# A decoder layer on one core: its loops written out, the value products cut into eight steps, and every attention step placed anew

## The chip, the cores and the metric

The kernel runs on one core of a Trainium2 chip. The metric is the device time of one execution in microseconds (us); less is better. Engines are named as the profile names them: PE (TensorE), ACT (ScalarE), DVE (VectorE), POOL (GpSimd) and SP (SyncE, which here only issues transfers).

## The reference

A post-norm decoder layer over 64 batch elements of 128 tokens, width 128, all in float32:

```
x = layernorm(x + self_attention(x))     16 heads of 8, in chunks of 16 tokens, once over
                                         neighbouring tokens and once over every third token
x = layernorm(x + cross_attention(x, ctx))   77 context tokens of width 96, one head of 128
x = layernorm(x + ffn(x))                8 experts, 128 -> 512 -> 128, silu(gate) * up,
                                         each weighted by a product of two softmaxes
```

## The kernel before, in words

The batch is cut into 16 groups (G) of T = 4 batch elements, so 512 tokens each. The feed-forward part (FFN) of group f = g-1 and the attention of group g run side by side. An iteration has 32 chunks (NCH), one for each quarter of each of the 8 experts. In a chunk n PE has three places: place 0 is the gate product of chunk n, place 1 its up product, place 2 the down product of chunk n-3. Each is a call of `three`, three matmuls 128x128 by 512 columns on the high and low parts of the operands. ACT takes silu of the gate and rounds the hidden values to their high part, DVE multiplies by up, POOL makes the low part `hL`.

The attention of the next group is cut into named steps. The table `AT` gives, for each engine, the chunk and the place (n, place) at which a step is issued; `walk` calls first the FFN part of that place and then the attention steps that stand there. Every engine runs in order; between engines only semaphores order the work. A step put later on an engine is therefore queued behind more FFN work, and a step put early can hold that engine until what it waits for is there. In the first group there is no FFN; instead the 24 pieces of weights are loaded by SP, rounded by ACT and split by POOL, one at the end of each n.

The steps that the change and the prediction touch:

- `av`, the value products of self attention: 272 calls of `matmul` for a group (64 rows, 32 columns of weights, 10 to 16 columns of data), which the profile shows as 544 weight loads and 544 matmuls. Before, they are four steps (p, phase) of two batch elements each, in two blocks: (0,0) and (0,1) at chunk 11 place 2, (1,0) and (1,1) at chunk 13 place 0. A phase waits for the phase before it through `av_done`.
- What feeds them: `exps` (ACT, exponentials of one half), `rs` (DVE, sums), `nm` (POOL, scaling), `tr` (DVE, transposition, which gives `pt_ready`), and `vd` (SP, the values copied to `Vst` through DRAM). What takes their result: `oc` (ACT), `ot` (DVE), `wo` (PE).
- `xs0`, `xs1`: the next group's tokens scaled by expert weight, handed over to the next iteration's FFN.

Group 0 (attention only), group 1, and the last FFN are written out. Groups 2 to 15 are one loop on each engine (`Fori(2, G)`; SP's ends one earlier), so that each engine takes 13 jumps back (SP 12).

Of the kernel before, what the change touches and what calls it, by code (L numbers as in the profile page):

```python
# [28 lines left out]
ACT = mybir.ActivationFunctionType  # L29
# [5 lines left out]
P = 128  # L35
HEADS, HD = 16, 8
CHUNK, DIL = 16, 3
QUAD = 4
NQ = HEADS // QUAD
BLK = 2 * CHUNK  # L40
PADT = 144
NLOC, NATR = 4, 5
# [38 lines left out]
PAIR = {name: n % 2 for n, name in enumerate(JOBS)}  # L81
DONE_AT = {name: n // 2 + 1 for n, name in enumerate(JOBS)}
DONE_PER = len(JOBS) // 2
PARTS = ((NLOC + DIL, 0, 0), (NLOC + DIL, 1, 1), (NBLK - 1, 2, 1))
# [4 lines left out]
def atrous_half(r):  # L89

    return list(range(DIL * BLK + r, P, DIL))
# [10 lines left out]


AT = {
# [18 lines left out]


def steps_of(engine):
# [13 lines left out]
def build_decoder(nc, x, ctx, cst, WqT, WkT, WvT, WoT, bq, bk, bv, bo, Wxq, Wxk, Wxv, bxq, bxk, bxv,  # L139
                  w_router, w_gating, w_gate, w_up, w_down, out):  # L140
    B, L, D = x.shape
    _, LC, DC = ctx.shape
    E, _, F = w_gate.shape
    G = B // T
# [8 lines left out]
    with ExitStack() as stack:  # L153
# [6 lines left out]
        def sem(name):  # L160
# [36 lines left out]
        rows, ones = yo[0:1, 0:2, :].rearrange("p b d -> p (b d)"), yo[0:1, 2, :]  # L197
# [8 lines left out]
        Pt = late[:, :].rearrange("p (b j v w k) -> p b j v w k", b=T, j=NBLK, v=2, w=2)  # L206
# [6 lines left out]
        Vcol = Vst[:, :, :, :, :].rearrange("p j b y (d x) -> p b j x (y d)", x=QUAD)  # L213
# [30 lines left out]
        cw = sb("cw", [P, T, E])  # L244
# [11 lines left out]
        pair_done = [sem("pair_done0"), sem("pair_done1")]  # L256
        xT_ready, q_ready, k_ready, xb_ready = sem("xT_ready"), sem("q_ready"), sem("k_ready"), sem("xb_ready")
        qbd_ready, qlast_ready, vS_ready = sem("qbd_ready"), sem("qlast_ready"), sem("vS_ready")
        vloc_in, vatr_in, av_open, av_done, sc_done, pad_ready = (sem(n) for n in (
            "vloc_in", "vatr_in", "av_open", "av_done", "sc_done", "pad_ready"))  # L260
# [48 lines left out]
        def _(sp):  # L309
# [75 lines left out]
                         Vst[0:PADT // DIL - BLK, 0, :, :, :].rearrange("p b y c -> p b (y c)")).then_inc(loc_out, 16)  # L385
            walk("SP", None, run_att(0, first=True))
            walk("SP", no_ffn, run_att(1))
            with sp.Fori(2, G - 1) as i:
                walk("SP", no_ffn, run_att(i, before=i - 2))
            walk("SP", no_ffn, run_att(G - 1, last=True, before=G - 3))  # L390
            store(G - 2)
# [5 lines left out]
        def _(pe):  # L397
            nc_pe = nc.tensor
# [15 lines left out]
            def run_att(g, first=False):  # L414
# [15 lines left out]
                def step(name, args):  # L430
                    if name == "xt":
# [3 lines left out]
                        t = pair[PAIR["xt"]]  # L435
# [6 lines left out]
                    elif name == "qk":  # L442
# [4 lines left out]
                        t = pair[PAIR["qk"]]  # L447
# [3 lines left out]
                    elif name == "sc":  # L451
                        b, = args
# [28 lines left out]
                        ins.then_inc(pair_done[PAIR["vn"]], 1)  # L481
                    elif name == "av":

                        p, phase = args
                        t = pair[PAIR["av"]]
                        if phase == 0:
                            pe.wait_ge(pt_ready, 2 * g + p + 1)
                        if p or phase:
                            pe.wait_ge(av_done, 3 * g + 2 * p + phase)
                        if p == 0 and phase == 0:  # L490
                            pe.wait_ge(vloc_in, 16 * LOC_DMAS * (g + 1))
                            pe.wait_ge(vatr_in, 16 * ATR_DMAS * (g + 1))
                            pe.wait_ge(s_ready, 3 * g + 2)
                        pe.sem_inc(av_open, 1)
                        for b in range(2 * p, 2 * p + 2):
                            local = [(phase, j, BLK * j + CHUNK * phase, 1, CHUNK) for j in range(NLOC)]
                            s = 1 - phase
                            far = [(s, NLOC + r, r + DIL * CHUNK * s, DIL, CHUNK) for r in range(DIL)]
                            for j, r, half in PARTS:
                                if half == s:  # L500
                                    far.append((s, j, DIL * BLK + r, DIL, len(atrous_half(r))))
                            for n in range(max(len(local), len(far))):
                                for x in range(QUAD):
                                    for bank, blocks in ((0, local), (1, far)):
                                        if n < len(blocks):
                                            s, j, at, step_, k = blocks[n]
                                            rows = slice(CHUNK * QUAD * s, CHUNK * QUAD * (s + 1))
                                            at += b * P
                                            ins = nc_pe.matmul(  # L509
                                                t[BLK * x:BLK * (x + 1), bank, at:at + step_ * (k - 1) + 1:step_],  # L510
                                                Vcol[rows, b, j, x], Pt[rows, b, j, x // 2, x % 2, 0:k],
                                                start=True, stop=True)
                        ins.then_inc(pair_done[PAIR["av"]] if p and phase else av_done, 1)
                    elif name == "kv":
                        pe.wait_ge(ctxT_ready, g + 1)
                        pe.wait_ge(s_ready, 3 * g + 3)
# [125 lines left out]
            walk("PE", None, run_att(0, first=True))  # L642
            pe.wait_ge(piece_lo, PIECES)
            walk("PE", run_ffn(0, None, 1), run_att(1))
            with pe.Fori(2, G) as i:
                walk("PE", run_ffn(i - 1, i - 2, i), run_att(i))
            walk("PE", run_ffn(G - 1, G - 2, None), None)
            for n in range(NCH - 3, NCH):
# [5 lines left out]
        def _(act):  # L654
# [171 lines left out]
            walk("ACT", None, run_att(0, first=True))  # L826
            tokens_high(0, first=True)
            walk("ACT", run_ffn(0, None, 1), run_att(1))
            with act.Fori(2, G) as i:
                walk("ACT", run_ffn(i - 1, i - 2, i), run_att(i))  # L830
            walk("ACT", run_ffn(G - 1, G - 2, None), None)
            high(G - 1, NCH - 1)
# [5 lines left out]
        def _(dve):  # L838
# [185 lines left out]
            links[0] = 0  # L1024
            walk("DVE", run_ffn(0, None, 1), run_att(1))
            links[0] = 0
            with dve.Fori(2, G) as i:
                links[0] = 0
                walk("DVE", run_ffn(i - 1, i - 2, i), run_att(i))
            walk("DVE", run_ffn(G - 1, G - 2, None), None)  # L1030
# [4 lines left out]
        def _(pool):  # L1035
# [105 lines left out]

            walk("POOL", None, run_att(0, first=True))
            walk("POOL", run_ffn(0, None, 1), run_att(1))
            with pool.Fori(2, G) as i:
                walk("POOL", run_ffn(i - 1, i - 2, i), run_att(i))
            walk("POOL", run_ffn(G - 1, G - 2, None), None)
            low(G - 1, NCH - 1)
# [25 lines left out]
```

## Time and profile before

| | |
|---|---|
| median of 3 runs | 1716.54 us (1716.38 to 1716.7) |
| profiled execution, its own time | 1724.91 us |
| its span, first to last instruction | 1723.1 us |
| PE busy, share of the span | 1576.3 us, 91% |
| ACT, DVE, POOL busy | 61%, 50%, 65% |
| mean granted clock of PE | 0.943 |
| start of the first FFN product | 98.5 us |
| last FFN product | 1712.6 us |

How to read it: a matmul's duration in the profile is its time in the pipeline, so consecutive matmuls overlap; what one costs is the distance between two starts. A count such as x144 merges matmuls that follow each other. Idle time in brackets is that of PE ahead of the row, with what the profile takes to have ended it; "issue" means that nothing it shows was waited for. The granted clock is a share of 2.4 GHz.

### The profile page before, as it was taken

To read this page: it belongs to the slowest core of one execution; us is meant where nothing else is said; L and a number is where in the kernel's file an instruction comes from. 1 tells how busy PE (TensorE), PEld (TensorE's weight loads), DVE (VectorE), ACT (ScalarE), POOL (GpSimd) and SP (SyncE) were. 2 spreads that over 40 slices of the span, in tenths; PEclk is the share of its full clock that TensorE was granted. 3 is DMA by queue.
4 is the path that set the end of the run, shared out by engine and by line. 5 is a ranking of instruction groups with operands and counts; after the bars stand their busy time and mean duration, and the time that the engine had idled before them with its cause. 6 is when DMAs were issued, how large, how long until landed. Compare 5 with 4: busy or idle time off the path is not lost.

```text
span 1723.1 us, 46659 instructions
## 1 busy us (share of the span) xinstructions
PE 1576.3 (91%) x17414; PEld 1285.3 (75%) x17414; DVE 855.1 (50%) x1738; ACT 1055.2 (61%) x1892; POOL 1119.9 (65%) x972
## 2 busy tenths in 40 slices
PE   3488999999999999999999999999999999999997
PEld 2367878777777877777777777877777777777876
DVE  4244545645546554554645455553554645455543
ACT  2355757657576765657657575765657656575764
POOL 5555767747567685766757566684756757566675
PEclk8579999989999999999999998998999999999999
DMA  4310010101001010010101001010010101001000
GB/s 118 84 32 3 18 24 1 40 2 27 15 1 40 1 40 2 22 20 1 40 2 29 13 10 32 1 40 2 23 19 1 40 2 31 11 4 29 0 7 6
DMA packets 123805, 36.07 MB, mean 21 GB/s; under 512 B 85746, under 2 KB 121588, under 8 KB 123636
## 3 DMA queue, kind: packets, MB, share of 16 engines
q1 hardware_dynamic: 122400, 32.97, 8.4%
q8 instruction: 156, 2.56, 0.6%
q10 hardware_dynamic: 1236, 0.44, 0.1%
q14 instruction: 13, 0.11, 0.0%
HBM read 21.80 MB, written 11.57 MB: 19 GB/s over the span
## 4 chain that ended last, share of the span: by engine, by line
PE 75%; issue 11%; POOL 10%; ACT 1%; DVE 1%; ACTq 0%; POOLq 0%; DMA 0%; DVEq 0%
PE ring L578 12%; PE ring L580 11%; PE ring L579 11%; POOL hL L1117 7%; PE pair L509 6%; PE y_ps L578 6%; PE pair L418 5%; PE y_ps L580 5%; PE y_ps L579 5%; PE ring L411 3%; POOL xs L1112 1%; PE pair L520 1%; PE pair L427 1%; PE pair L518 1%; PE pair L557 1%
## 5 line engine op out<-in xcount | busy, mean ns | idle before, releaser
L1117 POOL TENSOR_TENSOR hL<-sh,hH 128x512 fp32r<-128x512 f32 x512 | 655.9, 1290 | 439.2 <-ACT hH L773 439.1
L1014 DVE TENSOR_TENSOR sh<-sh,ring 128x512 f32<-128x512 f32 x512 | 350.8, 685 | 477.8 <-PE ring L580 323.9
L809 ACT ACTIVATE sh<-ring 128x512 f32<-128x512 f32 x512 | 306.9, 599 | 352.4 <-PE ring L580 318.5
L773 ACT CAST hH<-sh 128x512 fp32r<-128x512 f32 x512 | 314.9, 615 | 0.4 <-DVE sh L1014 0.4
L578 PE MATMUL y_ps<-hH,wH 128*128 128x512 f32 x512 | 218.8, 427 | 27.8 <-POOL hL L1117 27.8
L578 PE MATMUL ring<-x2H,wH 128*128 128x512 f32 x512 | 220.3, 430 | 2.1 <-DVE x2L L990 2.1
L578 PE MATMUL ring<-xsH,wH 128*128 128x512 f32 x512 | 220.1, 430 | 0.0
L580 PE MATMUL ring<-xsH,wL 128*128 128x512 f32 x512 | 206.5, 403 | 1.3 <-issue 1.3
L579 PE MATMUL ring<-xsL,wH 128*128 128x512 f32 x512 | 206.2, 403 | 0.0
L579 PE MATMUL ring<-x2L,wH 128*128 128x512 f32 x512 | 204.7, 400 | 0.0
L580 PE MATMUL ring<-x2H,wL 128*128 128x512 f32 x512 | 204.6, 400 | 0.0
L580 PE MATMUL y_ps<-hH,wL 128*128 128x512 f32 x512 | 201.9, 394 | 0.0
L579 PE MATMUL y_ps<-hL,wH 128*128 128x512 f32 x512 | 201.7, 394 | 0.0
L509 PE MATMUL pair<-late,Vst 64*32 64x16 f32 (+2 forms) x8704 | 107.7, 216 | 66.8 <-issue 61.9
L509 PEld LDWEIGHTS pair<-late,Vst 64*32 64x32 f32 x8704 | 99.3, 145 | 83.7 <-issue 83.7
L578 PEld LDWEIGHTS y_ps<-hH,wH 128*128 128x128 f32 x512 | 98.8, 193 | 58.5 <-issue 37.2
L1112 POOL TENSOR_TENSOR xs<-x,cw 128x512 f32<-128x512 f32 x128 | 134.5, 1050 | 11.7 <-DVE cw L979 7.0
L985 DVE TENSOR_TENSOR xsL<-ring,xsH 128x512 fp32r<-128x512 f32 x112 | 76.4, 682 | 106.3 <-ACT xsH L779 106.3
L578 PEld LDWEIGHTS ring<-xsH,wH 128*128 128x128 f32 x512 | 98.9, 193 | 28.8 <-DVE sh L1014 5.8
L1058 POOL TENSOR_TENSOR qo<-qv,cs 128x1024 f32<-128x1024 f32 x64 | 119.9, 1894 | 0.0
L580 PEld LDWEIGHTS ring<-xsH,wL 128*128 128x128 f32 x512 | 99.6, 195 | 24.7 <-issue 2.0
L578 PEld LDWEIGHTS ring<-x2H,wH 128*128 128x128 f32 x512 | 98.2, 192 | 23.4 <-issue 2.5
(143 smaller groups left out, 2478.5 us busy)
## 6 DMA issues: line engine op xcount, KB each, us to landing
x_in<-in_x SPq DMA_DIRECT2D x16, 256.0 KB, 3.0
v_loc<-vS SPq DMA_DIRECT2D x64, 64.0 KB, 1.8
Vst<-v_loc SPq DMA_DIRECT2D x128, 32.0 KB, 1.9
out<-yo SPq DMA_DIRECT2D x16, 256.0 KB, 2.3
v_atr<-vS SPq DMA_DIRECT2D x48, 64.0 KB, 2.0
Vst<-v_loc SPq DMA_DIRECT2D x192, 8.0 KB, 1.7
Vst<-v_atr SPq DMA_DIRECT2D x128, 24.0 KB, 1.8
sh<-in_w_gate SPq DMA_DIRECT2D x8, 256.0 KB, 4.2
```

The costliest lines, as they stand in the source:

```text
L418: ins = nc_pe.matmul(bank[BLK * 2 * s:BLK * 2 * (s + 1)], q[s], keys(Kq[:, :, b, :], j, s), start=True, stop=True)
L509: ins = nc_pe.matmul(t[BLK * x:BLK * (x + 1), bank, at:at + step_ * (k - 1) + 1:step_], Vcol[rows, b, j, x], Pt[rows, b, j, x // 2, x % 2, ...
L578: nc_pe.matmul(dst, wH[(slice(None), *w)][:, a:a + P], rh, start=start, stop=False)
L579: nc_pe.matmul(dst, wH[(slice(None), *w)][:, a:a + P], rl, start=False, stop=False)
L580: return nc_pe.matmul(dst, wL[(slice(None), *w)][:, a:a + P], rh, start=False, stop=stop)
L773: sc.copy(hH[:, n % 4, :], sh[:, n % 4, :]).then_inc(hH_ready, 1)
L809: sc.activation(sh[:, n % 4, :], ring[GATE_BANK[n % FC]][:, :], ACT.Silu).then_inc(silu_ready, 1)
L985: ve.tensor_tensor(xsL[:, e % 2, :], bank, xsH[:, e % 2, :].bitcast(F32), ALU.subtract)\
L1014: ve.tensor_tensor(sh[:, n % 4, :], sh[:, n % 4, :], ring[UP_BANK[n % FC]][:, :], ALU.mult)\
L1058: po.tensor_tensor(Qbd[:, b % 2], Qr[:, b, 0:SBLK].rearrange("p j (s k) -> p (j s) k", s=WIN) .unsqueeze(2).broadcast_to([P, n, QUAD, CHUNK]),
L1112: po.tensor_tensor(xs[:, :, :], x2[:, :, :], cw[:, :, e:e + 1].broadcast_to([P, T, P]), ALU.mult)\
L1117: po.tensor_tensor(hL[:, n % 4, :], sh[:, n % 4, :], hH[:, n % 4, :].bitcast(F32), ALU.subtract)\
```

## The change

The loops of all five engines become Python loops, so that the whole program stands written out. `av` becomes eight steps (p, phase, h), each of one batch element b = 2p + h; its waits on `pt_ready` and `av_done` stand at h = 0 only. On PE the eight steps lie at chunk 11 places 1 (two steps) and 2, chunk 12 place 2, chunk 13 places 0 and 2, and chunk 14 place 0 (two steps). All other entries of `AT` are set anew; many of them only move by a place without passing another instruction of their engine. The number of matmuls and of all operations stays as it was.

```diff
-        ("sc", 1): (4, 1), ("sc", 2): (6, 1), ("sc", 3): (6, 1), ("av", 0, 0): (11, 2), ("av", 0, 1): (11, 2),
-        ("av", 1, 0): (13, 0), ("av", 1, 1): (13, 0), ("kv",): (13, 1), ("wo",): (14, 1), ("x1t",): (18, 2),
+    "PE": {("xt",): (0, 1), ("qk",): (1, 0), ("vn",): (1, 1), ("sc_last",): (2, 1), ("sc", 0): (4, 1),
+        ("sc", 1): (4, 1), ("sc", 2): (6, 1), ("sc", 3): (6, 1), ("av", 0, 0, 0): (11, 1), ("av", 0, 0, 1): (11, 1),
+        ("av", 0, 1, 0): (11, 2), ("av", 0, 1, 1): (12, 2), ("av", 1, 0, 0): (13, 0), ("av", 1, 0, 1): (13, 2),
+        ("av", 1, 1, 0): (14, 0), ("av", 1, 1, 1): (14, 0), ("kv",): (14, 1), ("wo",): (14, 1), ("x1t",): (18, 2),
...
-        ("xs0",): (31, 1)},
+        ("xs0",): (30, 0)},
...
-        ("exps", 1): (10, 1), ("oc",): (12, 0), ("kv",): (15, 0), ("ln1",): (17, 1), ("x1t",): (18, 1),
-        ("qx",): (18, 1), ("ex",): (20, 0), ("pt",): (21, 0), ("ln2",): (24, 1), ("x2t",): (26, 0),
-        ("cw",): (27, 0), ("xs0",): (31, 1)},
+    "ACT": {("kp",): (0, 0), ("xt",): (0, 0), ("qk",): (1, 1), ("vn",): (1, 1), ("exps", 0): (5, 0),
+        ("exps", 1): (10, 0), ("oc",): (13, 2), ("kv",): (15, 2), ("ln1",): (17, 0), ("x1t",): (18, 0),
+        ("qx",): (19, 0), ("ex",): (20, 1), ("pt",): (21, 1), ("ln2",): (24, 1), ("x2t",): (26, 0),
+        ("cw",): (27, 2), ("xs0",): (30, 1)},
...
+    "DVE": {("qk",): (1, 0), ("k2",): (1, 1), ("sc_last",): (3, 0), ("sm", 0): (5, 0), ("rs", 0): (6, 0),
+        ("sm", 1): (8, 0), ("tr", 0): (10, 0), ("rs", 1): (10, 1), ("tr", 1): (11, 2), ("ot",): (13, 1),
...
+        ("xs0",): (30, 0)},
...
-        ("qe", 3): (4, 1), ("nm", 0): (5, 2), ("nm", 1): (10, 1), ("pow1",): (14, 1), ("x1t",): (16, 0),
-        ("pow2",): (23, 1), ("xs0",): (28, 1), ("xs1",): (30, 2)},
+        ("qe", 3): (3, 2), ("nm", 0): (8, 2), ("nm", 1): (10, 1), ("pow1",): (15, 2), ("x1t",): (20, 2),
+        ("pow2",): (23, 1), ("xs0",): (27, 0), ("xs1",): (30, 0)},
-    "SP": {("xl",): (0, 1), ("vs",): (1, 1), ("vd", "L", 0): (1, 1), ("vd", "L", 1): (4, 1), ("vd", "A", 0): (7, 1),
-        ("vd", "A", 1): (7, 1), ("st",): (16, 2)}}
+    "SP": {("xl",): (0, 1), ("vs",): (1, 0), ("vd", "L", 0): (1, 1), ("vd", "L", 1): (5, 2), ("vd", "A", 0): (6, 2),
+        ("vd", "A", 1): (7, 2), ("st",): (21, 0)}}
...
-                        p, phase = args
+                        p, phase, h = args
...
-                        if phase == 0:
+                        if phase == 0 and h == 0:
                             pe.wait_ge(pt_ready, 2 * g + p + 1)
-                        if p or phase:
-                            pe.wait_ge(av_done, 3 * g + 2 * p + phase)
+                        if h == 0 and (p or phase):
+                            pe.wait_ge(av_done, 7 * g + 4 * p + 2 * phase)
...
-                        for b in range(2 * p, 2 * p + 2):
+                        b = 2 * p + h
...
-            with pe.Fori(2, G) as i:
+            for i in range(2, G):
                 walk("PE", run_ffn(i - 1, i - 2, i), run_att(i))
```

The loops of ACT, DVE, POOL and SP are edited in the same way.

## Rows read from the trace of the kernel before

**Rows 1.** The page: the instruction queue of PE, with packets and MB.
```profile
q8 instruction: 156, 2.56, 0.6%
```

**Rows 2.** PE's waits: line, releaser, us in total, times, longest us.
```profile
PE pair L509 <- issue: 61.9, 34, 9.9
...
PE y_ps L578 <- POOL hL L1117: 27.8, 16, 2.4
```

**Rows 3.** Timeline of PE at a jump back (start, us, operation, count, idle before).
```profile
713.22 0.40 PE L580 MATMUL y_ps<-hH,wL 128*128 128x512 f32 x1
715.56 0.47 PE L578 MATMUL y_ps<-hH,wH 128*128 128x512 f32 x1 [1.94 <-POOL hL L1117]
```

**Rows 4.** Timeline of PE from group 1 into group 2, no jump.
```profile
200.59 0.40 PE L580 MATMUL y_ps<-hH,wL 128*128 128x512 f32 x1
200.82 0.40 PE L578 MATMUL y_ps<-hH,wH 128*128 128x512 f32 x1
```

**Rows 5.** Timeline of PE in the value products of one looped group.
```profile
752.06 1.66 PE L509 MATMUL pair<-late,Vst 64*32 64x16 f32 x144
753.87 0.71 PE L509 MATMUL pair<-late,Vst 64*32 64x16 f32 x48
756.04 1.03 PE L509 MATMUL pair<-late,Vst 64*32 64x16 f32 x80 [1.46 <-issue]
...
758.02 0.63 PE L580 MATMUL ring<-x2H,wL 128*128 128x512 f32 x1
758.45 0.63 PE L578 MATMUL ring<-xsH,wH 128*128 128x512 f32 x1
...
761.16 2.15 PE L509 MATMUL pair<-late,Vst 64*32 64x16 f32 x160
765.26 1.31 PE L509 MATMUL pair<-late,Vst 64*32 64x16 f32 x112 [1.95 <-issue]
```

**Rows 6.** Timeline of PE in the value products of group 0.
```profile
45.75 1.68 PE L509 MATMUL pair<-late,Vst 64*32 64x16 f32 x144 [9.91 <-issue]
...
50.59 1.76 PE L509 MATMUL pair<-late,Vst 64*32 64x16 f32 x127 [2.55 <-issue]
54.80 1.40 PE L509 MATMUL pair<-late,Vst 64*32 64x16 f32 x113 [2.45 <-issue]
```

**Rows 7.** Timeline of PE behind the value products of group 1.
```profile
140.65 0.50 PE L578 MATMUL ring<-x2H,wH 128*128 128x512 f32 x1
140.99 0.40 PE L579 MATMUL ring<-x2L,wH 128*128 128x512 f32 x1
...
147.09 1.44 PE L509 MATMUL pair<-late,Vst 64*32 64x16 f32 x126 [1.43 <-issue]
...
150.83 0.80 PE L580 MATMUL ring<-xsH,wL 128*128 128x512 f32 x1 [1.31 <-issue]
```

**Rows 8.** Stretches: us, PE busy (count), granted clock, DMA share, GB/s.
```profile
303.50:406.50 103.00, 99.22 (x1088) 0.93 0.08 18
...
921.00:1024.00 103.00, 96.65 (x1090) 0.98 0.08 18
```

**Rows 9.** The chain in order of time, where four groups' value products start.
```profile
340.03 1.60 PE pair L509 x107
...
444.46 1.60 PE pair L509 x107
...
958.22 1.61 PE pair L509 x107
...
1060.12 1.60 PE pair L509 x107
```

**Rows 10.** All looped and overlapped groups as one stretch, PE alone.
```profile
98.00:1638.00 1540.00, 1462.48 (x16301) 0.96 0.08 17
```

**Rows 11.** Timeline of DVE: the second transposition of the group of rows 5.
```profile
756.61 1.38 DVE L929 STREAM_TRANSPOSE late<-big 128x1152 f32<-128x1152 f32 x1 [1.66 <-POOL big L1077]
```

**Rows 12.** Timeline of SP's issues in group 0.
```profile
40.43 3.81 SPq L368 DMA_DIRECT2D Vst<-v_atr  x8
```

More of the change, by code:

```diff
@@ L387, in _ @@
             walk("SP", no_ffn, run_att(1))
-            with sp.Fori(2, G - 1) as i:
+            for i in range(2, G - 1):
                 walk("SP", no_ffn, run_att(i, before=i - 2))
@@ L482, in step @@
                     elif name == "av":
-                        p, phase = args
+                        p, phase, h = args
                         t = pair[PAIR["av"]]
-                        if phase == 0:
+                        if phase == 0 and h == 0:
                             pe.wait_ge(pt_ready, 2 * g + p + 1)
-                        if p or phase:
-                            pe.wait_ge(av_done, 3 * g + 2 * p + phase)
-                        if p == 0 and phase == 0:
+                        if h == 0 and (p or phase):
+                            pe.wait_ge(av_done, 7 * g + 4 * p + 2 * phase)
+                        if p == 0 and phase == 0 and h == 0:
                             pe.wait_ge(vloc_in, 16 * LOC_DMAS * (g + 1))
@@ L494, in step @@
                         pe.sem_inc(av_open, 1)
-                        for b in range(2 * p, 2 * p + 2):
[L496 to L512, printed above, removed]
@@ L513, in step @@
-                        ins.then_inc(pair_done[PAIR["av"]] if p and phase else av_done, 1)
+                        b = 2 * p + h
+                        local = [(phase, j, BLK * j + CHUNK * phase, 1, CHUNK) for j in range(NLOC)]
+                        s = 1 - phase
+                        far = [(s, NLOC + r, r + DIL * CHUNK * s, DIL, CHUNK) for r in range(DIL)]
+                        for j, r, half in PARTS:
+                            if half == s:
+                                far.append((s, j, DIL * BLK + r, DIL, len(atrous_half(r))))
@@ new lines, in step @@
+                        for n in range(max(len(local), len(far))):
+                            for x in range(QUAD):
+                                for bank, blocks in ((0, local), (1, far)):
+                                    if n < len(blocks):
+                                        s, j, at, step_, k = blocks[n]
+                                        rows = slice(CHUNK * QUAD * s, CHUNK * QUAD * (s + 1))
+                                        at += b * P
+                                        ins = nc_pe.matmul(
+                                            t[BLK * x:BLK * (x + 1), bank, at:at + step_ * (k - 1) + 1:step_],
+                                            Vcol[rows, b, j, x], Pt[rows, b, j, x // 2, x % 2, 0:k],
+                                            start=True, stop=True)
@@ L514, in step @@
+                        ins.then_inc(pair_done[PAIR["av"]] if p and phase and h else av_done, 1)
                     elif name == "kv":
@@ L828, in _ @@
             walk("ACT", run_ffn(0, None, 1), run_att(1))
-            with act.Fori(2, G) as i:
+            for i in range(2, G):
                 walk("ACT", run_ffn(i - 1, i - 2, i), run_att(i))
@@ L1026, in _ @@
             links[0] = 0
-            with dve.Fori(2, G) as i:
+            for i in range(2, G):
                 links[0] = 0
@@ L1143, in _ @@
             walk("POOL", run_ffn(0, None, 1), run_att(1))
-            with pool.Fori(2, G) as i:
+            for i in range(2, G):
                 walk("POOL", run_ffn(i - 1, i - 2, i), run_att(i))
```

9 rows, old and new, of the table AT are left out of this document.

## The prediction, made before the changed kernel was run

> **What bounds the kernel now.** I read the page first: PE is busy for 91% of the span, the other engines for 50 to 65%, so the question is what PE does in the rest and whether all its busy time is needed. The number of its instructions doesn't change; what can change is its idle time and its clock. PE's waits put nearly all idle time after the first group into two places [rows 2]: 61.9 us ahead of the value products (line 509), ended by "issue", and 27.8 us ahead of the down product (line 578), put down to POOL's `hL`. Everything else that PE waits for lies in group 0 or at the end.
>
> The second place is not POOL. It stands where the iteration ends, between the down product of chunk 31 and the first one of the next chunk 0 [rows 3]. The same passage without a jump, from the written-out group 1 into group 2, has its two products 0.23 us apart [rows 4]. The wait occurs 13 times, once for each jump; the three other occurrences of the 16 lie behind the last chunk and make 2.1 us together. So it is the jump back, after which PE has no instructions.
>
> The first place is also a lack of instructions. PE's code arrives in packets of 2.56 MB / 156 = 16.4 KB [rows 1]. In group 0 the value products stop, go on for 127 matmuls, and stop again [rows 6]; each of these has its own weight load, so a packet holds about 256 instructions. In group 1 a stop ends at 147.09, 126 more matmuls and two FFN products follow (256 instructions again), and the next stop ends at 150.83 [rows 7], 3.74 us later. So one packet is on its way while one is being used, and from the start of one packet the one behind the next takes up to 3.7 us. In the looped group the first stop comes at matmul 192, so the packet before began at matmul 64, about 0.7 us into the block, and the stop ends at 756.04 [rows 5]: 3.2 us. I take 3.4 us. At the pace of 144 matmuls in 1.66 us [rows 5], 256 instructions last 1.5 us, so a block of 272 matmuls (544 instructions) meets one stop of some 1.5 us, and there are two blocks to a group [rows 5].
>
> The third loss is the clock. After a block the FFN products stand 0.43 us apart [rows 5], against 0.23 at full clock: 1.2 GHz instead of 2.4, following a block and its stop. Over groups 1 to 15 the mean is 0.96 [rows 10], so 2 x 0.04 x 1540 = 123 us at the lower level. Its price: a period from value product to value product takes 104.43 us at a mean of 0.93 and 101.90 us at 0.98 [rows 8, 9]. That is 2.5 us for 2 x 0.05 x 103 = 10.3 us more at the lower level, 0.25 us for each (the value products themselves hardly feel it), so about 30 us in the whole run.
>
> **Part 1, no loops.** Removed: 13 jumps. Between the two products of rows 3 lie 2.34 us, against 0.23: 2.1 us each, 13 x 2.1 = 27.7 us; by the idle totals, 27.8 - 2.1 = 25.7 [rows 2]. I take -27, with ends -25 and -28. Would a wait for data appear in its place? In rows 4 the same products follow without one. The other engines jump too, but PE alone is the bound there.
>
> The Trainium skill says the same of jumps (Runtime: NRT & Kernel Launch, Instruction fetch mechanics): prefetch is sequential, and a taken branch forces a fetch before execution goes on. It also says that crossing a block boundary is mostly hidden, and gives PE room for 2048 instructions. By that rule no stop could fall into a block of 544 instructions; rows 5 to 7 show them, so the trace decides. By the rule the stops would be something else and part 2 would be worth nothing, which is the third rival.
>
> **Part 2, eight steps.** Between them now lie, in order: 144 value matmuls; one product call (three matmuls, 0.7 us); 64; three calls (2.05 us); 64; one call (0.7); 72; two calls and four transposes (about 2.0); 72; one call (0.7); 128. The calls bring few instructions (some 10 each with their waits), so they give the fetch time. Walking this list with 1.5 us for 256 value instructions and 3.4 us for the fetch, from different points at which a packet may begin in the first block: beginning at its instruction 0, stops of 1.7 and 0.7 us; at 64, 1.0 and 1.1; at 128, 1.0 and 1.2; at 192 or 240, 0.6 in all. The code is written out, so the point shifts from group to group, and the mean is about 1.6 us a group. Before, it is (61.9 - 16.8 of group 0) / 15 = 3.0 us. So -1.4 x 15 = -21 us. The ends: 0 if the stops only move, -45 if all go.
>
> Against it: a change from FFN products to value products and back costs the pipeline something. Behind a block the first product is followed at 0.34 us instead of 0.23 [rows 7]; I take 0.1 for each edge, so 0.2 for a block, as an estimate from that row. Six blocks in place of two: +0.8 us. The pause for `av_done` inside a block goes, since products now lie there: the first 144 matmuls take 1.66 us and the next starts 1.81 us after the first [rows 5], about 0.2 us twice with refilling, -0.4 us. Together +0.4 x 15 = +6 us, ends 0 and +12.
>
> **Part 3, the clock.** The lower clock follows stretches with little work in them: a dense block and its stop. With products between and shorter stops, I expect it less often, but while it lasts more of the time is FFN products, which feel it fully. I take the 30 us down by a third, -10. The ends: -30 if it never falls, and upward the second rival.
>
> **Part 4, the steps placed anew.** I went through all five queues. Most entries pass nothing. Those that do, with what is queued behind them:
> - DVE `tr` 0 now stands ahead of the multiplication of chunk 10 and delays it by 1.4 us, the duration of its twin [rows 11]; the gate of chunk 12 is the first to need it, with the new first block (some 1.7 us) and four calls before. Hidden.
> - The last value block of p = 1 needs the second transposition, done at 756.61 + 1.38 = 757.99 [rows 11]. PE now begins the value products one call earlier, at about 751.35 on that scale, and reaches chunk 13 after 144 + 64 + 64 matmuls and five calls: 751.35 + 1.9 + 0.8 + 0.8 + 2.1 + 0.8 + 0.75 = 758.5. It is met with 0.5 us to spare and more with a stop; if missed, the cost is tenths of a us a group.
> - ACT `oc` waits for the end of the value products at chunk 13, behind silu 13 where it was ahead of it; what is queued behind is silu 14. PE has up 14, `kv`, `wo` and down 11 meanwhile, over 4 us, against about 2 us for `oc`, the copy and silu. Hidden, as is `ot` ahead of `wo`.
> - POOL `nm` 0 goes from chunk 5 to 8, `x1t` from 16 to 20, past `hL` of three or four chunks: these come sooner, the steps still in time for `tr` 0 and for chunk 22. `xs0` goes ahead of `hL` of chunk 27, which PE needs three chunks later. PE's `xs0` at chunk 30 comes a chunk earlier, for which the weights are ready.
> - SP's 24 copies of values keep their order and stand behind the same waits in all groups but group 0. There two go behind one more weight piece, and `nm` 0 on POOL behind three. The last copies are issued until 44.2 [rows 12] and the value products start at 45.75 [rows 6]; I take +1.5 us once, ends 0 and +4.
>
> **The sum.** -27 - 21 + 6 - 10 + 1.5 = -50.5 us. The profiled execution took 1724.91 us (span 1723.1), which is 8.4 above the median of the runs; its changed twin should take about 1674, and the runs 1716.5 - 50.5 = 1666. I say 1665. This case's own range, from half to one and a half of parts 2 and 3, is 1650 to 1682.
>
> **The rivals.**
> - All stops and the low clock go. For it: both have one cause, dense blocks, and every block is now at most half as long. Against: 128 and 144 matmuls in a row still exceed a packet's pace, and my walk leaves a stop for every starting point. 1716.5 - 27 - 45 - 30 + 6 + 1.5 = 1622; from there to 1650.
> - The clock stays low through the whole stretch of the value products, chunks 11 to 14, since no part of it is full of products any more. Some 27 FFN products lie there, each 0.2 us longer [rows 5], with the transposes and `kv` about 6 us a group, against the 2 us that the lower clock now costs. 1716.5 - 27 - 21 + 6 + 1.5 + 15 x 4 = 1736. It decides from about 2.9 us a group more than now (the other terms give -40.5; -40.5 + 15 x 2.9 = +3). Against it: in group 1 the first products behind a block and a stop already run at the full clock [rows 7]. The Trainium skill speaks for it (TensorE: Matmul & The Clock Gate, A second HAM failure mode): many short idles between groups of matmuls made the clock swing in another kernel. No row here shows so many short blocks.
> - The stops do not shrink, only move: 1716.5 - 27 + 6 - 10 + 1.5 = 1687.
> - Writing out the loops gives nothing, because `hL` is what the row says or the long program is fetched worse: 1716.5 - 21 + 6 - 10 + 1.5 = 1693. Against it are rows 3 and 4.
>
> **How the numbers follow.** Forecast 0.52; all gone 0.18; stops remain 0.14; loops give nothing 0.06; clock low 0.10, of which 0.04 is strong enough to be slower, 0.02 within 0.2%, 0.04 still faster. A change of 0.2% (3.4 us) is about what a measurement of this kernel can tell from none. Faster 0.94, same 0.02, slower 0.04. The range 1636 to 1694 leaves out the better half of the first rival and the worse part of the clock rival, less than 0.2.
>
> **What would show it.** The product behind chunk 31 follows at 0.23 us in all groups. Waits of line 509 on "issue" fall from 45 to about 24 us outside group 0, at places that shift by group. The mean clock of groups 1 to 15 rises from 0.96 to 0.97 or more. A period from value product to value product is about 99 us, where it was 102 to 104 [rows 9]. The prediction is wrong if PE shows new waits at chunks 11 to 14 or 30 to 1, if the clock there lies at 0.5 for more than 7 us a group, or if group 0 ends more than 4 us later.

## The result, and the profile after

The changed kernel takes 1635.41 us (median of 4 runs, 1633.51 to 1639.99), the kernel before 1716.46 us (4 runs): a ratio of 0.953, 95% interval 0.951 to 0.954. The forecast was 1665 us (range 1636 to 1694); 81 us were gained where 51 had been worked out. The profiled execution took 1634.42 us (span 1632.6), where the one of before took 1724.91 (span 1723.1). The two spans are thus 90.5 us apart, 9 more than the medians: the profiled execution of before lies 8 us above its median, that of after 1 us below. The account below is one of the two profiled executions.

The page after: busy time and share of the span for each engine, the granted clock in 40 slices, PE's instruction queue, and the shares of the chain that ended last.

```profile
PE 1546.6 (95%) x17414; PEld 1256.6 (77%) x17414; DVE 870.3 (53%) x1738; ACT 1061.5 (65%) x1892; POOL 1123.0 (69%) x972
...
PEclk8579999999999999999999999999999999999999
...
q8 instruction: 140, 2.29, 0.5%
...
PE 94%; issue 2%; POOL 1%; ACT 1%; DVE 1%; SPq 0%; ACTq 0%; DMA 0%; POOLq 0%; DVEq 0%
```

As many matmuls as before; PE is busy for 30 us less and idle for 61 us less. The 16 packets of instructions fewer than in [rows 1] go with PE's jumps: every profiled kernel with PE's loop written out has 140 packets, and the changed kernel with its loops put back has 156 again. That the 16 are code fetched once more at a jump is inferred.

PE's waits from the first FFN product on (line, releaser, us, times, longest):

```profile
PE pair L510 <- issue: 15.3, 19, 1.7
PE y_ps L579 <- POOL hL L1118: 2.3, 3, 1.4
PE ring L579 <- DVE x2L L991: 2.1, 1, 2.1
PE y_ps L579 <- issue: 0.9, 1, 0.9
```

Beside [rows 2]: of the 27.8 us put down to `hL` the three at the end of the kernel are left, and the stops in the value products fall from 45.1 us (61.9 less the 16.8 of group 0) to 15.3.

Where the loop jumped back there is now no seam. The timeline of PE, down 28, down 29 and gate 0 of a later group, beside [rows 3]:

```profile
871.09 0.39 PE L581 MATMUL y_ps<-hH,wL 128*128 128x512 f32 x1
871.32 0.39 PE L579 MATMUL y_ps<-hH,wH 128*128 128x512 f32 x1
...
872.00 0.39 PE L579 MATMUL ring<-x2H,wH 128*128 128x512 f32 x1
```

The value products of a group without a stop, beside [rows 5] (lines 579 to 581 are the FFN products):

```profile
812.13 1.71 PE L510 MATMUL pair<-late,Vst 64*32 64x16 f32 x144
813.77 0.50 PE L579 MATMUL y_ps<-hH,wH 128*128 128x512 f32 x1
814.11 0.40 PE L580 MATMUL y_ps<-hL,wH 128*128 128x512 f32 x1
...
814.66 0.84 PE L510 MATMUL pair<-late,Vst 64*32 64x16 f32 x64
...
817.70 0.84 PE L510 MATMUL pair<-late,Vst 64*32 64x16 f32 x64
...
819.36 0.96 PE L510 MATMUL pair<-late,Vst 64*32 64x16 f32 x72
...
822.28 0.97 PE L510 MATMUL pair<-late,Vst 64*32 64x16 f32 x72
...
824.07 1.56 PE L510 MATMUL pair<-late,Vst 64*32 64x16 f32 x128
```

And one of the three groups in which the clock still falls. A stop of 1.42 us stands in the first block, and behind it FFN products are 0.43 us apart again, until 914:

```profile
907.04 1.59 PE L510 MATMUL pair<-late,Vst 64*32 64x16 f32 x137
910.05 0.30 PE L510 MATMUL pair<-late,Vst 64*32 64x10 f32 x7 [1.42 <-issue]
...
913.39 0.63 PE L581 MATMUL ring<-x2H,wL 128*128 128x512 f32 x1
913.82 0.50 PE L579 MATMUL ring<-xsH,wH 128*128 128x512 f32 x1
...
914.38 0.39 PE L581 MATMUL ring<-xsH,wL 128*128 128x512 f32 x1
```

The granted clock over the groups, beside [rows 10] (0.96) (us, PE busy, clock, DMA share, GB/s):

```profile
98.50:1600.00 1501.50, 1483.00 (x16540) 0.99 0.08 18
```

Added up from windows of a quarter us between the first value product of a group and its `x1t`, PE's granted clock was 1.2 GHz for 112.6 us before and for 13.7 us after, in 15 groups. This sum is called the low clock below.

The account of the 90.5 us, each term from the two traces:

| | forecast | measured | how |
|---|---|---|---|
| jumps | -27 | -28.9 | from `xs0`'s transposes to the next group's `xt`: 2.52 us without a jump, 4.48 to 5.12 in the 13 loops; the sum of what is over 2.52 |
| stops on "issue" | -21 | -30.2 | 45.1 + 1.3 before, 15.3 + 0.9 after |
| clock and edges between blocks | -10 + 6 | -27.3 | stretch from the first value product to `x1t`, less its waits and less the down product that now lies inside it: 27.64 us a group before, 25.82 after |
| group 0 | +1.5 | +0.7 | first FFN product at 98.5 and 99.2 |
| the rest | 0 | about -5 | 2.7 of it: `ax` follows the transposes of `pt` at 1.82 us instead of 2.00 in each group |

The same account on a second chip, where both kernels were profiled again (below, 82.9 us between the spans), gives -29.1 for the jumps, -23.6 for the stops, -27.2 for clock and edges, and +2.2 for group 0. The term for clock and edges is thus no accident of one profile.

### The profile page after: what moved, and what is told of

Its sections match the earlier page's. It is cut to its first block, busy times and chain, and to the rows that moved or that the text cites. A ratio compares the mean times of both kernels' runs of the same rounds, so it can differ in the third digit from the quotient of the medians.

```text
span 1632.6 us, 43451 instructions
## 1 busy us (share of the span) xinstructions
PE 1546.6 (95%) x17414; PEld 1256.6 (77%) x17414; DVE 870.3 (53%) x1738; ACT 1061.5 (65%) x1892; POOL 1123.0 (69%) x972
## 4 chain that ended last, share of the span: by engine, by line
PE 94%; issue 2%; POOL 1%; ACT 1%; DVE 1%; SPq 0%; ACTq 0%; DMA 0%; POOLq 0%; DVEq 0%
PE ring L579 16%; PE ring L581 14%; PE ring L580 14%; PE y_ps L579 8%; PE y_ps L581 7%; PE y_ps L580 7%; PE pair L510 7%; PE pair L419 5%; PE ring L412 3%; PE pair L428 1%; PE pair L558 1%; PE pair L450 1%; PE pair L521 1%; PE pair L540 1%; PE pair L546 1%
## 5 line engine op out<-in xcount | busy, mean ns | idle before, releaser
L579 PE MATMUL ring<-xsH,wH 128*128 128x512 f32 x512 | 215.2, 420 | 0.0
L581 PE MATMUL ring<-xsH,wL 128*128 128x512 f32 x512 | 201.4, 393 | 0.0
L580 PE MATMUL ring<-x2L,wH 128*128 128x512 f32 x512 | 201.3, 393 | 0.0
L580 PE MATMUL ring<-xsL,wH 128*128 128x512 f32 x512 | 200.6, 392 | 0.0
L510 PEld LDWEIGHTS pair<-late,Vst 64*32 64x32 f32 x8704 | 103.4, 146 | 66.6 <-issue 66.5
L510 PE MATMUL pair<-late,Vst 64*32 64x16 f32 (+2 forms) x8704 | 114.2, 214 | 34.6 <-issue 34.2
L579 PEld LDWEIGHTS ring<-xsH,wH 128*128 128x128 f32 x512 | 96.7, 189 | 27.8 <-DVE sh L1015 4.8
L581 PEld LDWEIGHTS ring<-x2H,wL 128*128 128x128 f32 x512 | 96.7, 189 | 21.9
```

The lines of the kernel that those rows point to most:

```text
L510: ins = nc_pe.matmul(t[BLK * x:BLK * (x + 1), bank, at:at + step_ * (k - 1) + 1:step_], Vcol[rows, b, j, x], Pt[rows, b, j, x // 2, x % 2, ...
L579: nc_pe.matmul(dst, wH[(slice(None), *w)][:, a:a + P], rh, start=start, stop=False)
L580: nc_pe.matmul(dst, wH[(slice(None), *w)][:, a:a + P], rl, start=False, stop=False)
L581: return nc_pe.matmul(dst, wL[(slice(None), *w)][:, a:a + P], rh, start=False, stop=stop)
```

## The experiments

They ran on other chips, each kernel beside runs of the kernel before on its chip, which took 1723 to 1728 us there. Compare ratios, or times that are given beside each other. Waits and low clock are those of one profiled execution each. In the cuts below, `-` and `+` lines of the table show only the entries that change.

### Loops alone, on all engines and on PE alone

```diff
-            with pe.Fori(2, G) as i:
+            for i in range(2, G):
```

In the first kernel the loops of all five engines are written out, in the second PE's only; value steps and table as before.

> The kernel before with its loops written out on all five engines and nothing else: four value steps in two dense blocks, the old table. Theory A (a jump back costs PE 2.1 us, 13 times, in every run): about 1716.5 - 27 = 1689 us, product behind chunk 31 at 0.23 us, stops in the value blocks unchanged at 45 us outside group 0, mean clock of groups 1 to 15 still 0.96. Theory B (the jump costs less when the run is not profiled, which would explain why the two profiled runs lie 90 us apart and the medians 81): about 1697 us timed, with a profiled time near the timed one. Theory C (the loops cost nothing, the rest did it all): 1716.

> The kernel before with PE's loop alone written out; ACT, DVE, POOL and SP keep theirs. If only PE's own jump costs time, the same as with all loops written out (within 3 us). If the jumps of the other engines hold PE up as well, part of the 27 us remains: PE would show waits for ACT, DVE or POOL at chunks 31 and 0, and the time would lie between 1695 and 1716.

Measured: 1712.7 us against 1727.3 (ratio 0.993, interval 0.990 to 0.996), and 1714.2 us with PE alone (0.994, 0.991 to 0.996). Both intervals leave out 1, and the two kernels agree, so C is wrong, and no part of the gain needs the other engines' loops; but 14.6 us were gained, not 27. The profiled execution took 1711.3, near the median, so B explains nothing either. PE's waits with no loops, from the first FFN product on:

```profile
PE pair L509 <- issue: 57.6, 35, 2.6
...
PE y_ps L578 <- POOL hL L1117: 2.1, 3, 1.1
PE ring L580 <- issue: 1.6, 1, 1.6
```

The jumps' 26 us are gone as expected, but the stops in the value blocks, which A had unchanged at 45 us, are 58 us, and the low clock is 130 us. The timeline shows how, two stops in one block, the second 128 matmuls (9 and 119) after the first:

```profile
437.90 1.52 PE L509 MATMUL pair<-late,Vst 64*32 64x16 f32 x135
441.10 0.31 PE L509 MATMUL pair<-late,Vst 64*32 64x11 f32 x9 [1.68 <-issue]
441.59 1.36 PE L509 MATMUL pair<-late,Vst 64*32 64x16 f32 x119 [0.18 <-PE pair L509]
445.58 0.31 PE L509 MATMUL pair<-late,Vst 64*32 64x11 f32 x9 [2.62 <-issue]
```

In the loop, the stops stand at the same value products in each group, 192 and 432 of the 544, so two a group. Written out, the place moves from group to group, and some groups meet three. The prediction had the price of the jump right and missed that the loop's fixed place was worth something to the dense blocks.

### The new steps with the loops put back

```diff
-            for i in range(2, G):
+            with pe.Fori(2, G) as i:
```

On the changed kernel, all engines.

> The changed kernel with its loops put back on all engines: eight value steps and the new table, 13 jumps. Theory A: 1635.4 + 27 = 1662 us, with 2.1 us between chunk 31 and chunk 0. Theory B: about 1654 us timed. If the parts don't add (the place of the packets is now the same in every looped group), the stops in the value steps are the same in each group, somewhere between 0 and 2.4 us, and shift the time by up to 20 us either way.

Measured: 1682.7 us against 1727.3 (0.975, 0.972 to 0.979). The changed kernel stands at 0.953 to 0.954, so putting the loops back costs 2.2% of the time before, some 37 us, more than the 27 of A. The waits:

```profile
PE pair L510 <- issue: 31.1, 31, 1.8
PE y_ps L579 <- ACT hH L774: 9.2, 8, 1.3
PE y_ps L579 <- issue: 7.7, 5, 1.7
```

The last two are the 13 jumps. They are put down to ACT eight times and to "issue" five times, which is one more sign that the name in such a row is not the cause. The fixed place of the packets costs the steps 31 us of stops here, where the written-out kernel has 15 to 21, and the low clock is 34 us where that has 14 to 21. The jumps themselves are cheaper in this kernel: by the measure of the account, 19.8 us, or 1.5 us each, where the kernel before had 28.9. Why is open. Of the outcomes expected it is thus the third, a shift by place.

### Dense blocks with everything else changed

```diff
-("av", 0, 0, 0): (11, 1), ("av", 0, 0, 1): (11, 1), ("av", 0, 1, 0): (11, 2), ("av", 0, 1, 1): (12, 2),
-("av", 1, 0, 0): (13, 0), ("av", 1, 0, 1): (13, 2), ("av", 1, 1, 0): (14, 0), ("av", 1, 1, 1): (14, 0)
+("av", 0, 0, 0): (11, 2), ("av", 0, 0, 1): (11, 2), ("av", 0, 1, 0): (11, 2), ("av", 0, 1, 1): (11, 2),
+("av", 1, 0, 0): (13, 0), ("av", 1, 0, 1): (13, 0), ("av", 1, 1, 0): (13, 0), ("av", 1, 1, 1): (13, 0)
```

> The changed kernel with its eight value steps at the two old places (four at chunk 11 place 2, four at chunk 13 place 0), no products between; no loops, everything else as changed. Theory A (splitting the blocks is what cut the stops and the low clock): stops back at 3 us a group and the clock at 0.96, together 30 + 28 us, so about 1693 us, the same as the kernel before without loops. Rival (the other steps' new places gave part of it): clearly under 1685 us.

Measured: 1705.5 us against 1727.3 (0.989, 0.986 to 0.993). As A had it, the stops are back, at 52.4 us, and so is the low clock, at 122.8 us in the value stretches:

```profile
PE pair L510 <- issue: 52.4, 35, 2.5
```

Against the changed kernel's ratio this is 3.6 to 3.7% more, some 62 us where the whole change gave 81: splitting the blocks is the main part. With loops written out and dense blocks, the median with the new table is 7 us under that with the old one (1705.5 and 1712.7). The runs with the old table scatter over 12 us, so this pair alone does not show it.

### The same chip for before and after, and the new steps in the old table

Two of these are the two kernels unchanged. The third has the loops written out and the eight steps at their new places, with the old table otherwise, but for `oc` and `kv`:

```diff
-("oc",): (12, 0)
+("oc",): (13, 2)
-("kv",): (13, 1)
+("kv",): (14, 1)
```

> The kernel before, unchanged, for a profile of it on the chip on which the next three run. Its time is that of the kernel before. If the differences between chips lie in PE's instruction supply, then on a chip where this kernel is slower than 1716 us its waits on issue and behind chunk 31 are longer than the 45 and 26 us of the first profile, and FFN products keep 0.23 us.

> The changed kernel, unchanged, timed beside the others on this chip: ratio 0.953 to the kernel before, as measured first, if the gain doesn't depend on the chip. If the chips differ in how fast instructions come, the ratio is smaller on the chip where the kernel before is slower.

> The kernel before without loops and with the value products in the eight steps and places of the changed kernel; the rest of the old table is kept, but for what this needs (oc at chunk 13 place 2 on ACT, kv at chunk 14 place 1 on PE). If the other new places are worth nothing, as the prediction had it, the time is that of the changed kernel within 3 us. If they gave a part, it is 5 to 10 us slower; the dense-block kernel with the new table was 7 us faster than the one with the old table.

Measured, beside each other: before 1722.8 us, after 1646.0 (ratio 0.954, 0.951 to 0.957), old table 1652.8 (0.958, 0.955 to 0.960). The gain is the same share on both chips. The 6 us between chips for the kernel before do not lie in its stops: its waits are those of the first profile (43.7 us on "issue", 26.0 at the jumps). Its low clock is 122.9 us where it was 112.6, which may be half of them. The changed kernel has 20.5 us of stops and 20.5 us of low clock here, 15.3 and 13.7 there; its stops stand at nearly the same value products on both chips, but many are longer here. The old table is 7 us slower than the new one. Its profiled execution took 1660.8 us, 8 above its median and 14.8 more than that of the changed kernel. It has 23.1 us of stops and 41 us of low clock instead of 20.5 and 20.5, one wait of 2.0 us put down to ACT's `hH` where the changed kernel has one of 1.5 us on "issue", and a new wait of 0.17 us a group for `tr` 0, which stood behind the multiplication of chunk 10:

```profile
PE pair L510 <- issue: 23.1, 20, 2.4
PE pair L510 <- DVE late L930: 2.5, 15, 0.2
```

So the new places of the other steps were worth about 7 us, where the prediction had them at nothing. In the two profiled executions 2.5 us of the difference are the wait that they took away; some 3 us are stops, and 20.5 us of low clock at the 0.45 us or so that each costs in such kernels (0.41 to 0.48, see below) would be 9. Why stops and clock differ is not shown; a few moved instructions also move the packets.

### Shifting the packets by instructions that do nothing

The kernel before, loops and blocks kept, with N more semaphore increments on PE at the end of group 0. They compute nothing.

```diff
             walk("PE", None, run_att(0, first=True))
+            for _ in range(N):
+                pe.sem_inc(av_open, 1)
```

> The kernel before, loops and dense blocks kept, with 96 more semaphore increments in PE's stream at the end of group 0, where PE waits for weights anyway; they do no work. Theory A (packets of 256 instructions at fixed places of the code; a block of 544 instructions meets a stop at each packet's end but the first): a packet now begins some 32 instructions into the first block instead of 128, so each looped group meets three stops instead of two, the waits on issue outside group 0 rise from 44 to 65 to 75 us, and the kernel is 20 to 30 us slower than before, for 96 instructions outside the loop. Rival (the stops depend on how much comes in a block, not on where packets begin): unchanged within 4 us.

> The same with 224 increments: a packet now begins some 160 instructions into the first block, and the second stop of the group stays the last. Theory A: two stops a group as in the kernel before, 40 to 48 us, and the time within 5 us of it, though more instructions are added than in the other. Rival: the same as the other.

Measured: N = 96 takes 1786.2 us against 1728.0 (1.035, 1.031 to 1.038), N = 224 takes 1773.4 (1.027, 1.022 to 1.031). A had 20 to 30 us for N = 96 and at most 5 for N = 224. Part of both is a cost that I had not foreseen: an increment takes PE 0.15 us, and they were not hidden. The first FFN product starts at 111.8 us and 130.7 us instead of 98.9, which is 13 and 32 us of the differences. What is left is 45 us for N = 96 and 13 us for N = 224. So A's times were missed, by 15 and by 8 us, and its order of the two was right. The timeline of N = 96 in one looped group:

```profile
886.30 1.66 PE L509 MATMUL pair<-late,Vst 64*32 64x16 f32 x144
889.69 1.50 PE L509 MATMUL pair<-late,Vst 64*32 64x16 f32 x128 [1.73 <-issue]
893.16 0.79 PE L578 MATMUL ring<-x2H,wH 128*128 128x512 f32 x1 [1.97 <-issue]
...
897.43 1.66 PE L509 MATMUL pair<-late,Vst 64*32 64x16 f32 x144
899.24 1.15 PE L509 MATMUL pair<-late,Vst 64*32 64x16 f32 x96
902.63 0.47 PE L509 MATMUL pair<-late,Vst 64*32 64x16 f32 x32 [2.24 <-issue]
```

Three stops a group, as theory A had it; the first two are exactly 128 matmuls apart. In all 14 looped groups the stops stand at value products 144, 272 and 512, where the kernel before has them at 192 and 432: 48 earlier, which is 96 instructions, or that and one packet of 128 load and matmul pairs later. With N = 224 they stand at 208 and 448, which is 112 earlier and one packet later. From the first FFN product on, the waits on "issue" with N = 96 are 57.5 us in the blocks and 28.7 in the product behind them (42.4 less the 13.7 of the increments). That is 86 us instead of 46, more than the 65 to 75 expected, and the low clock is 164 us instead of 113 to 123. That 96 instructions outside the loop move every stop inside it by 48 pairs, and cost 40 us of stops, settles what "issue" means here: the wait belongs to the place where a packet ends. For N = 224, the 48.8 us in the blocks are just over the 40 to 48 expected, with a low clock of 106 us; but a new stop follows the jump eleven times, which no theory had. Presumably the jump now lands near the end of a packet:

```profile
PE pair L509 <- issue: 48.8, 30, 2.0
PE ring L578 <- issue: 33.4, 1, 33.4
...
PE pair L437 <- issue: 10.4, 11, 1.2
```

### Spreading the steps further

All eight steps apart, with one and two FFN calls between them in turn:

```diff
+("av", 0, 0, 0): (11, 1), ("av", 0, 0, 1): (11, 2), ("av", 0, 1, 0): (12, 1), ("av", 0, 1, 1): (12, 2),
+("av", 1, 0, 0): (13, 1), ("av", 1, 0, 1): (13, 2), ("av", 1, 1, 0): (14, 1), ("av", 1, 1, 1): (14, 2),
+("kv",): (15, 0), ("wo",): (15, 1)
```

These are PE's. On ACT `oc` goes to (14, 2), on DVE `ot` to (14, 1) and `wo` to (15, 1), on POOL `pow1` to (16, 0).

> The changed kernel with its eight value steps spread further: one to each place, with one and two FFN calls between them in turn (chunk 11 places 1 and 2, 12 places 1 and 2, 13 places 1 and 2, 14 places 1 and 2), kv and wo moved to chunk 15, and oc, ot, DVE's wo and pow1 moved along. Theory A (a packet of some 256 instructions takes 3.1 to 3.7 us, and a stop is what is left of it): a packet now lasts about 3.3 us, so the stops outside group 0 fall from 16 us to under 5 and the lower clock after them goes: 15 to 22 us less than the changed kernel, ratio to it 0.987 to 0.991. Rival (each edge between value and FFN products costs 0.1 us, the term of the prediction): two more blocks a group than the changed kernel cost 0.4 us each group, +6 us, and the gain is 9 to 16 us.

Measured, beside the changed kernel: 1638.6 us against its 1646.0 (0.949, 0.946 to 0.952, to the kernel before). That is 7 us, less than either A (15 to 22) or the rival (9 to 16) had. The stops are nearly gone and the low clock with them: there is none at all in the value stretches. But a new wait stands in every group:

```profile
PE ring L579 <- DVE xsL L986: 8.4, 15, 0.6
PE pair L510 <- issue: 4.8, 11, 0.9
```

The two further blocks seem to cost 0.3 us each (the stretch of a group without low clock, less its waits, is 26.1 us with eight blocks and 25.45 with six), so the edges are real, as the rival had them, and dearer than the forecast's 0.2. `kv` and `wo` moved in the same kernel, and no run separates that. The second version puts `pow1` back to (15, 2) and PE's `wo` to (15, 0):

> The spread steps with two entries put back: pow1 on POOL at chunk 15 place 2, ahead of hL of chunk 15, and PE's wo at place 0 of chunk 15 behind kv. If the 8.4 us of waits for xsL come from the late ln1 (it stood ahead of the rounding of the scaled tokens on ACT), they go, and it is 7 to 9 us faster than the first spread version, 15 us faster than the changed kernel: about 0.990 of it.

Measured: 1626.2 us against 1728.0, ratio 0.942 (0.939 to 0.944). The waits for `xsL` are gone and 2.7 us of stops are left outside group 0. By the ratios it is 13 us faster than the first spread version, more than the 7 to 9 expected; it is 1.2% faster than the changed kernel by their ratios, and the fastest of all.

### An idle time without a dense block

In the spread version, `wo` directly behind the last value step, so that PE waits there for ACT and DVE:

```diff
-("kv",): (15, 0), ("wo",): (15, 0)
+("wo",): (14, 2), ("kv",): (15, 0)
```

> The spread steps with PE's wo directly behind the last value step, ahead of kv: PE then idles some 1.5 us in each group until ACT and DVE have copied the result, with no dense block around it. If an idle time of the length of a stop is enough to bring the lower clock, it comes back behind it in many groups (mean clock of groups 1 to 15 under 0.985). If it takes a dense block of value products and a stop together, the clock stays at 1.00 and the cost is the idle time alone, about 15 x 1.5 = 22 us.

Measured: 1664.8 us, 38.6 more than the version that it was made from, with 21.2 us of new waits outside group 0. The other 17 us go with the clock: PE is at 1.2 GHz for 37.6 us in the value stretches, where it was 0, in 11 of 15 groups. One of them, timeline and then the granted clock by windows of one us:

```profile
742.89 0.84 PE L510 MATMUL pair<-late,Vst 64*32 64x16 f32 x64
745.14 1.51 PE L528 MATMUL pair<-woT,qo 128*128 128x128 f32 x8 [1.41 <-DVE qo L934]
746.30 0.77 PE L579 MATMUL ring<-x2H,wH 128*128 128x512 f32 x1
746.87 0.63 PE L580 MATMUL ring<-x2L,wH 128*128 128x512 f32 x1
```

```profile
744.00:745.00 1.00, 0.00 (x0) 1.00 0.00 0
...
746.00:747.00 1.00, 1.00 (x6) 0.50 0.00 0
...
751.00:752.00 1.00, 1.00 (x6) 1.00 0.00 0
```

The expected mean, under 0.985 "or else 1.00", was not met by either half; the measured mean, 0.99, lies between them. An idle time as long as a stop, with short value blocks ahead of it, is enough in most groups; a dense block is not needed. But idle time alone is not enough either. At its jumps the kernel before left PE idle for 1.7 to 2.4 us between FFN products, which is longer, and the clock fell behind one of the 13. Over the five profiled kernels with a loop on PE it fell behind 8 of 65. Ten us from two jumps on, the one with the fall and one without (the clock stands behind the count):

```profile
613.40:623.40 10.00, 10.00 (x47) 0.85 0.13 38
715.60:725.60 10.00, 10.00 (x51) 1.00 0.14 40
```

So the low clock comes with an idle time among value products, short blocks or long. Each idle time of this experiment brings 2.5 us of it; each stop of over 1.2 us in the kernel before brings 3.8, so that dense blocks may add to it, which no run separates. Nor does length alone decide: with the loops put back, three groups with a stop of 1.75 us or more kept the full clock, and on the second chip the changed kernel had the low one behind a stop of 0.94.

## Why the prediction was off, step by step

**Jumps: right.** -27 forecast, -28.9 measured; PE's own loop alone gives the whole effect, and no wait takes the jumps' place. The reading that the row's `hL` was not the cause held: in the loops put back the same waits carry another name. What the sum left out is the interaction: alone, writing out the loops gave 14.6 us, since dense blocks lose with the packets' place moving what the jumps give; with split blocks it is worth some 37 us. The price is not a constant of the jump either: 2.2 us each in the kernel before, 1.5 with the new steps in loops.

**Stops: mechanism right, size short.** The walk through the list gave 1.6 us a group. The traces show 1.1 us on the first chip and 1.5 on another, in both cases within the walk's own spread of 0.6 to 2.4; the prediction had no way to know the places. The forecast term was -21, the measured -30.2 and -23.6. The padded kernels and the spread ones confirm the walk where it was most exposed: three stops a group after a shift by 96 instructions, almost none in the spread kernels, where by the estimate ahead of them a packet lasts 3.3 us. The Trainium skill (Runtime: NRT & Kernel Launch, Instruction fetch mechanics) calls the crossing of a block mostly hidden; here it is so among FFN products, and not among small matmuls: 31 of the 32 stops on "issue" of the kernel before stand in or right behind a value block, and the other lasts 0.3 us. The prediction took from the same section that no stop could fall into a block of 544 instructions; but the section also says that the instruction memory is only two such blocks of 256 deep, and with that the stops 128 load and matmul pairs apart agree.

**Clock: the step that failed.** The prediction took the 30 us of the low clock "down by a third", -10 us, and gave no working for the third. The low clock fell by 88%, from 112.6 to 13.7 us, and the row of clock and edges measured -27.3 where -4 was forecast, the largest miss of the sum. I had tied the clock to the dense blocks, which only become half as long; what it goes with is long stops among value products, and the stops of over 1.2 us fell from 30 (of 32) to 4 (of 21). The idle-time experiment shows that such a stop is enough in most groups. The series of kernels agrees roughly: stops of 2.7 and 4.8 us in all go with no low clock, 15 with 14 us, 20.5 with 20.5, 23 with 41, 31 with 34, 44 to 59 with 106 to 130, 86 with 164. Within the kernels with dense blocks the two do not rise together: 45.1 us of stops and 58.9 us both go with 112.6 us.

How the other part of the miss divides stays open. At the forecast's own price of 0.25 us for each us at 1.2 GHz, the 98.9 us less are -25. The remaining 8 or 9 us lie in the price or in the edges. Within the groups of the kernel before, a us of low clock goes with 0.29 us of length, so that the price was nearly right there: -29 for the clock, and edges near nothing. Within the groups of the kernels with split steps it is 0.41 to 0.48: -41 to -47, and edges of +13 to +20, for which 0.3 us a block would give +18.

**Edges: right in kind.** 0.2 us a block was the estimate; the step from six to eight blocks gives 0.3. From two to six, what was changed here, they are not separated from the clock.

**Places of the other steps: nearly right.** None of the new waits that I had looked for is there: PE meets the second transposition in time, `oc` and `ot` are hidden. Their worth of about 7 us was not seen. Group 0 came 0.7 us later, not 1.5, and 2.2 us on the second chip.

**The rivals.** The first, that stops and low clock go altogether, gave 1622 to 1650, and the measured time lies in its middle; it had no need to be complete, since a third of the stops left with almost none of the clock's loss was enough. Its reason, that both losses have dense blocks as their one cause, is half right: the idle-time experiment has the low clock without them. The clock held low through chunks 11 to 14 did not occur: where it falls there, it was low for 3.4 or 6.8 us, and it returned among the steps in two of the three groups and 3.4 us behind the last step in the third. Stops that only move did occur, but in the kernel with dense blocks. What stays open: why the profiled execution of before lay 8 us above its median, so in which terms the 9 us lie by which the account exceeds the 81 us of the medians, and the remaining 2 us of the account.

## What to carry to other kernels

Count the instructions, not only the work. Where they are as short as PE's value products here (11.5 ns for a load and a matmul), ask whether the supply of instructions sets the pace; what helped here was long instructions strewn between short ones. A loop fixes where the supply breaks, for good or ill: 96 instructions outside the loop moved the time by 45 us, or 2.6%, beyond their own cost, and a comparison of two versions may measure that alone. When stops are removed, price the clock with them: here 65% less of the one came with 88% less of the other.

## What the runs showed of the hardware that was not expected

- A semaphore increment in PE's stream takes about 0.15 us when nothing else is to be done: 33.4 us for 224 and 13.7 us for 96.
- A jump costs PE 2.0 to 2.6 us in the kernel before and 1.5 us on average with the new steps in loops. With N = 224 a second stop of 0.7 to 1.2 us followed it 11 times.
- An idle time of 1.4 us behind short value blocks was followed by a fall of the clock from 2.4 to 1.2 GHz in 11 of 15 groups, for 3.4 us each time; an idle time of 1.7 to 2.4 us between FFN products in 1 of 13.
- 144 matmuls of 64 rows and 32 columns with their weight loads take 1.66 us, 11.5 ns each.
